# Delta-rule layer: the value projection moved from ahead of the first gram product to between the query sums

**Profiler page.** One profiled execution on the slowest core, in us unless ns is written; L12 is line 12 of the kernel. 1 busy time (PEld: TensorE's weight loads), 2 busy tenths in 40 slices (PEclk: granted clock), 3 DMA queues, 4 the chain that ended last, 5 costly groups with the idle time before them and its releaser, 6 DMA issues. The chain is left out here.

```text
span 1052.1 us, 24155 instructions; the slowest of 8 cores (1035.2 to 1052.1 us)
## 1 busy us (share of the span) xinstructions
PE 828.9 (79%) x10219; PEld 552.7 (53%) x10219; DVE 701.2 (67%) x1511; ACT 473.2 (45%) x1196; POOL 136.8 (13%) x108
## 2 busy tenths in 40 slices
PE   5556567788694756879649979999999768799977
PEld 1111132222442445858536757768876646678755
DVE  4677665999584589887556747777777232365644
ACT  0000007862163744622116747777676124567636
POOL 0000010000002112000014000000000003657450
PEclk9899998999796887668859989999999767899989
DMA  9999930000101887200032131010100581144500
GB/s 281 330 333 337 340 122 0 0 1 0 49 0 57 215 224 191 84 1 4 1 117 55 17 68 38 24 45 14 49 4 3 166 298 46 52 147 158 160 2 3
DMA packets 17613, 106.15 MB, mean 101 GB/s; under 512 B 1985, under 2 KB 6625, under 8 KB 7905
## 3 DMA queue, kind: packets, MB, share of 16 engines
q1 hardware_dynamic: 17506, 104.61, 31.9%
HBM read 87.73 MB, written 0.10 MB: 83 GB/s over the span
## 5 line engine op out<-in xcount | busy, mean ns | idle before, releaser
L1633 PE MATMUL lstm_psG<-shared,lstm_xm 128*32 128x128 f32 (+1 forms) x3056 | 167.9, 315 | 9.6 <-issue 8.5
L1642 PE MATMUL lstm_psG<-lstm_w,lstm_hT 128*32 128x256 f32 x2016 | 136.3, 381 | 0.2 <-ACT lstm_hT L1465 0.2
L349 PE MATMUL emb_acc<-gene_ring 128*64 128x512 f32 x312 | 82.1, 653 | 61.8 <-DVE gene_ring L317 61.7
L317 DVE TENSOR_TENSOR gene_ring<-gene_ring 128x2048 f32<-128x2048 f32 x38 | 87.1, 2292 | 53.2 <-DMA gene_ring<-in_genes 53.2
L1633 PEld LDWEIGHTS lstm_psG<-shared,lstm_xm 128*32 128x32 f32 x3056 | 102.9, 112 | 29.5 <-issue 13.3
L1642 PEld LDWEIGHTS lstm_psG<-lstm_w,lstm_hT 128*32 128x32 f32 x2016 | 65.7, 110 | 44.4 <-ACT lstm_hT L1465 13.5
L349 PEld LDWEIGHTS emb_acc<-gene_ring 128*64 128x64 f32 x312 | 20.2, 145 | 122.8 <-DVE gene_ring L317 97.1
L593 DVE TENSOR_TENSOR_SCAN mamba_state<-mamba_dA,mamba_du 128x1088 f32<-128x1088 f32 x32 | 74.3, 2399 | 0.1
L648 PE MATMUL mamba_psO<-mamba_state,mamba_wa 128*128 128x512 f32 x128 | 62.5, 610 | 11.0 <-DVE mamba_state L593 11.0
L1456 ACT ACTIVATE lstm_sig<-lstm_psG 128x256 f32<-128x256 f32 x128 | 49.1, 384 | 37.8 <-PE lstm_psG L1642 36.2
L305 ACT ACTIVATE emb_feat<-emb_swap_ps 128x512 f32<-128x512 f32 x1 | 1.0, 1032 | 144.7 <-PE emb_swap_ps L361 144.7
(11 more groups left out here) (488 smaller groups left out, 1672.0 us busy)
## 6 DMA issues: line engine op xcount, KB each, us to landing
gene_ring<-in_genes SPq DMA_DIRECT2D x38, 1120.0 KB, 16.5
delta_y_rolled<-delta_y SPq DMA_DIRECT2D x16, 896.0 KB, 5.5
group_ring<-in_g_qkv SPq DMA_DIRECT2D x8, 1224.5 KB, 9.6
shared<-in_g_w SPq DMA_DIRECT2D x4, 2048.0 KB, 12.1
group_w_ring<-in_g_w SPq DMA_DIRECT2D x4, 2048.0 KB, 21.6
lstm_w<-in_lstm SPq DMA_DIRECT2D x1, 2560.0 KB, 9.5
shared<-in_lstm_early SPq DMA_DIRECT2D x1, 2112.0 KB, 8.3
lstm_maskB<-lstm_mask_rows SPq DMA_DIRECT2D x1, 2048.0 KB, 15.8
```

The costliest lines, as they stand in the source:

```text
L317: nc.vector.tensor_tensor(w, w, m, ALU.mult).then_inc(s_masked, 1)
L349: ins = nc.tensor.matmul(acc[half * ROWS:(half + 1) * ROWS, q * HALF:(q + 1) * HALF], rows[:, EMB + P:EMB_ROW], rows[:, lo:lo + HALF], sta ...
L1633: ins = mm(gate_bank(g, lo, hi, slice(j * TRACK_ROWS, (j + 1) * TRACK_ROWS)), xm[:, t % 2, e * PICKS:(e + 1) * PICKS, :].rearrange("p k b ...
L1642: ins = mm(gate_bank(g, lo, hi, slice(j * TRACK_ROWS, (j + 1) * TRACK_ROWS)), hT[:, g, j * TRACK_ROWS:(j + 1) * TRACK_ROWS], w("wh")[:, e ...
```

**Timings so far.**

- time, median of 3 runs: 1062.92 us (1058.94 to 1067.63)
- profiled execution, its own time: 1053.96 us
- its span, slowest core: 1052.1 us (cores: 1035.2 to 1052.1)
- PE busy: 828.9 us (79%)
- DVE busy: 701.2 us (67%)
- ACT busy: 473.2 us (45%)
- gram products (L2112), PE busy: 37.9 us
- feature products (L1951), DVE busy / idle before them: 37.6 us / 29.2 us, for the rolled copies by DMA
- relu evictions (L1888), ACT busy / idle before them: 33.1 us / 23.6 us, mostly for DVE

**Computes.**

```python
qkvb = jnp.einsum('lbd,ed->lbe', h, W_qkvb).reshape(slen, bsz, N_HEAD, 3 * D_HEAD + 1)
q, k, v, beta = jnp.split(qkvb, [D_HEAD, 2 * D_HEAD, 3 * D_HEAD], axis=-1)
beta = jax.nn.sigmoid(beta)
q = _dpfp(q)        # relu(x), relu(-x), times its rolls by 1 and 2, divided by the sum
k = _dpfp(k)
denom_acc = jnp.cumsum(k, axis=0)
denominator = jnp.einsum('lbhd,lbhd->lbh', denom_acc, q)[..., None]
def step(W, inp):
    qt, kt, vt, bt = inp
    v_old = jnp.einsum('bhd,bhde->bhe', kt, W)
    delta = bt * (vt - v_old)
    W = W + jnp.einsum('bhd,bhe->bhde', kt, delta)
    out = jnp.einsum('bhd,bhde->bhe', qt, W)
    return (W, out)
_, out = jax.lax.scan(step, W0, (q, k, v, beta))
out = SCALE * out / (denominator + EPS)
```

**Change tried.** The eight value products leave their place behind the projection of head 2. One of them now stands ahead of the query sums of each head, and writes one of two banks of `delta_psY`. ACT no longer copies them out as a whole: behind the last gram matrix it reads them from PSUM head by head and multiplies by the key sums as it does. The multiplication in place and its semaphore `rhs` go. The products for the LSTM layer, which use the same banks, wait for ACT's last reads.

```diff
         def values_bank(j):
-            return psV[:, :] if j % 2 == 0 else psB[:, 0, :]
+            return psY[:, j % 2, :]
...
@@ ACT @@
-            for j in range(PAIRS):
-                act.wait_ge(s["vps"], j + 1)
-                a(V[:, j, :, 0:DDIM], values_bank(j).rearrange("p (h d) -> p h d", d=DDIM), ACT.Copy
-                  ).then_inc(s["v"], 1)
...
-            for k in range(DHEADS):
-                h = head_at(k)
-                for j in range(PAIRS):
-                    ins = a(V[:, j, h, 0:DDIM], V[:, j, h, 0:DDIM], ACT.Copy, scale=sumk[:, h, j:j + 1])
-                ins.then_inc(s["rhs"], 1)
+            for j in range(PAIRS):
+                act.wait_ge(s["vps"], j + 1)
+                for h in range(DHEADS):
+                    ins = a(V[:, j, h, 0:DDIM], values_bank(j)[:, h * DDIM:(h + 1) * DDIM], ACT.Copy,
+                            scale=sumk[:, h, j:j + 1])
+                ins.then_inc(s["v"], 1)
...
@@ PE @@
                     project(2)
-                    for j in range(PAIRS):
-                        if j >= 2:
-                            pe.wait_ge(s["v"], j - 1)
-                        mm(values_bank(j), xt[:, j * P:(j + 1) * P], w("v"), start=True, stop=True
-                           ).then_inc(s["vps"], 1)
...
-                elif h == 0:
-                    pe.wait_ge(s["v"], PAIRS)
...
+            def values(j):
+
+                if j >= 2:
+                    pe.wait_ge(s["v"], j - 1)
+                mm(values_bank(j), xt[:, j * P:(j + 1) * P], w("v"), start=True, stop=True).then_inc(s["vps"], 1)
+
             for h in range(DHEADS):
+                values(h)
                 pe.wait_ge(s["zsum"], h + 1)
                 for j in range(PAIRS):
                     ins = mm(psQ[:, h * PAIRS + j:h * PAIRS + j + 1], ZQ[:, h, j * P:(j + 1) * P], w("eps"),
...
             for e in range(MOE):
+                pe.wait_ge(s["v"], min(PAIRS - 1 + e, PAIRS))
                 if e >= 2:
                     pe.wait_ge(s["less"], e - 1)
...
                 if j == 0:
                     pe.wait_ge(s["dt"], 1 + k * PARTS // DHEADS)
-                    pe.wait_ge(s["rhs"], k + 1)
```

More of the change, by code:

```diff
@@ L1787, in delta_attention @@
         names = ("w", "kq", "x", "xps", "xT", "vps", "v", "bps", "beta", "yps", "y0", "z", "gs", "gsread", "early", "lessps", "less",
-                 "sum", "rhs", "zeros", "eye", "biased", "zsum", "sums", "sumq", "diag", "ac", "inverse", "dt", "wps",
+                 "sum", "zeros", "eye", "biased", "zsum", "sums", "sumq", "diag", "ac", "inverse", "dt", "wps",
                  "first", "bps2", "below", "solved", "u", "ops", "o", "otps", "aps", "ord")
```

**After the run.** About level: a run takes 0.5% more time than it did.

The kernel after the change takes 1067.06 us in the median of 22 runs, the kernel before 1061.49 us in as many beside them: ratio 1.005, 95% interval 1.003 to 1.0071. It is slower by about 5 us. Within the layer, 7 us were lost between the last gram product and the first solve, about 2 us were won ahead of that and nearly 2 us in the solves behind it.

What follows compares the result with a forecast made beforehand. PE's stream at the low clock was to bound the first solve: 12.5 us inserted against 4.0 slack, 8.5 later, less 2 gained, +6.5 us; weighed with a high-clock case at 1061, forecast 1068 us, range 1058 to 1075.

Steps and rivals of the forecast that it cites:

- The early gain: Start of the feature pipeline: without eight copies ACT evicts head 2 2.1 us earlier; 1 to 2 us gained by the sums.
- ACT's new copies would cost nothing: Query sums: ACT's scaled copies number 64 as before and replace eight wide ones, so ACT keeps up at no cost.
- The late loss: Between sums and first solve: value products in PE's stream exceed its slack, putting the first solve 8.5 us later.
- 12.5 us of insertion: PE's query sums: eight value products at the low clock, 13.8 us less some hidden weight loads.
- 6.5: First solve: 8.5 us later, less 2 us gained at the feature start, a net +6.5 us.
- The reason given against a loss of over 1%: Whole kernel: such a loss needs the full 13.8 us and none of the gain at the feature start; chance 0.13.
- the full 13.8 us: PE's query sums: eight value products at 1.72 us each, low clock, before subtracting hidden weight loads.
- The rival that came close: PE's sums: denser stream raises the clock early, insertion 6.9 us, kernel about 2 us faster at 1061; three in ten.
- both prices: PE's value products, per pass: 0.86 us while the clock is low, 0.43 us at the full clock.

**Why the prediction was right, and where it was off.**

**The cause.** Eight value products were put into PE's stream between the last gram product and the first solve. That stream runs mostly at 1.2 GHz and had only 4 us of slack behind DVE. It grew from 25.1 to 36.0 us up to the first LSTM product (medians of the cores); 3.5 us of that were hidden, as PE's wait for DVE shrank, and the first solve stood 46.2 us behind the last gram product instead of 39.0. With six of the eight products cut to 8 columns, every semaphore and copy left in place, it was 39.1 us and the kernel at 0.9987 of the one before (0.9954 to 1.0021); with the change as it is, the ratio is 1.005 (1.003 to 1.0071).

**The early gain: right.** The prediction said that ACT, free of the copies of values, would evict head 2 about 2 us earlier, that the loop of eviction, roll DMAs and DVE product would keep the shift, and that 1 to 2 us would be gained. The last gram product came 2.2 us earlier, counted from the beta product. With the products in the gaps of the feature stage, and none between the sums, it came 2.5 us earlier and the whole kernel took 0.9961 of before (0.9929 to 0.9993). That ACT's new copies would cost nothing was right too: ACT idled for 3.38 us ahead of each group of eight, and PE was occupied for 31.60 of 31.60 us.

**The late loss: right in mechanism, too large.** Forecast were 12.5 us of insertion, 4.0 of them hidden, 8.5 left; measured were 10.9, 3.5 and 7.2 (medians, which need not add up). The mis-sized term is the clock: every inserted product was priced at the low one, but the first two ran at the high one. On core 6 they took 1.12 and 1.10 us instead of 2.05, and the first eight sums 1.84 us instead of 3.41. The sums had begun at the high clock before the change too; but there it lasted 2.9 us from the last gram product on, and now it lasts 5.8 us (medians of the cores). At the low clock a product cost 5.12 - 3.41 = 1.71 us on core 6, eight of them 13.7 us, and 2.9 us more at twice the speed give back about 2.9 us. That makes 10.8 us, an estimate from these rows, next to the 10.9 us measured. On core 3 the high clock lasted into the fourth head, and the stretch to the first solve was only 42.8 us.

**A term that was missing.** From the first solve to the last output product the layer took 37.7 us instead of 39.5. The forecast had nothing for this part. The rows agree with a clock kept up: after the change PE comes to the solves with 0.78 us of idle time and does the first 64 passes in 1.98 us (core 6), before with 4.00 us and 2.41 (core 3). The other kernels side with this. In the two where PE idled for 0.8 to 1.0 us ahead of the solves (the change, and the change with narrow products) the first 10 us of the solves were granted 0.71 in the median of the cores, and the part took 37.7 and 37.1 us. In the three where it idled for 3 us or more (before, doubled products, products in the gaps) it was 0.50 to 0.52, and 39.5, 39.7 and 38.9 us. No run changed the idle time alone, so the idle time as the cause is not shown. The sum for the layer is then 7.2 - 2.2 - 1.8 = 3.2 us by medians of the parts, and 3.8 us by the median of the whole; forecast were 6.5. For the kernel the ratio means 3 to 7.5 us (0.003 and 0.0071 of 1061 us).

**What was luck.** The forecast of 0.5% met the measured ratio of 1.005 to the digit, but its parts did not. The late loss was 1.3 us too large, the gain in the solves was not in it, and the 6.5 us were then lowered to 5 for a rival that did not come. The reason given against a loss of over 1% was also miscounted: the full 13.8 us with none of the early gain, less the 4.0 us of slack, are 9.8 us, which is 0.9%.

**The rival that came close.** The prediction gave three in ten to a clock that is high by the denser stream, with the end 2 us below before. With eight products the clock did not stay up, but with sixteen it does: with every value product issued twice the granted clock was 1.00 over the whole stretch on all eight cores, the stretch took 28.3 us instead of 36.0, and the kernel was at 0.998 of before (0.9949 to 1.0011). So the loss is the product of two things, the inserted columns and the low clock. At 2.4 GHz even twice the insertion hides behind DVE. Nothing in the rows before the change could tell on which side a denser stream of this kind would fall; that the prediction named both prices was what they allowed.

The Trainium skill ("TensorE: Matmul & The Clock Gate", Part 1) says that the clock gate passes 1.2 or 2.4 GHz depending on how busy PE has been recently. The two levels agree with the rows (0.50 and 1.00). The busy time that the profile counts does not tell them apart here, though: PE was occupied for 31.60 of 31.60 us at 0.50 after the change, and for 28.10 of 28.10 us at 1.00 with the doubled products.

**What to carry to other kernels.**

Before work moves from an idle stretch into a stream that "has room", read three numbers there: the slack behind the engine that bounds the stretch, the granted clock, and the price of one pass at that clock. A float32 pass of 512 columns cost 0.86 us here at 1.2 GHz and 0.43 us at 2.4, and at the high clock the work around them nearly halves as well (eight sums in 1.84 us instead of 3.41). So eight inserted products cost 7 us at the first solve, and sixteen, with the clock high, cost nothing. The better place was the one where both engines were waiting anyway, for most of the products one behind a gram product: it kept the early gain and cost nothing at the end (0.9961 of the kernel before).

**What the runs showed of the hardware.**

More matrix work took less time. Sixteen value products and 64 one-column products took 28.3 us, eight value products and the same 64 took 36.0 us, and the 64 alone 25.1 us. Eight one-column products took 1.84 us at clock 1.00 and 3.41 us at 0.50. A weight load by itself took 0.19 us at the high clock and 0.34 us at the low one, so the loads follow the granted clock too.

The clock fell again in the solves, whose passes are small (32x32 weights, 64 columns), and it fell sooner where PE had idled longer ahead of them. With the doubled products PE was at 1.00 until it had idled 3.1 us for DVE; the clock fell 0.2 to 1.2 us behind the first solve (lowest and highest core), the next 10 us were granted 0.52 on core 6, and 62 passes took 3.25 us there. After the change PE had idled 0.78 us, the clock fell only 3.8 to 6.9 us behind the first solve, and 64 passes took 1.98 us on core 6. That the idle time alone makes this difference was not tested.
